# Node stage of a four-layer graph network on 128 partitions in place of 125, with x loaded transposed as 64 and 96 rows

## The chip, the cores and the metric

The kernel runs on one core of one Trainium2 chip. Time is device microseconds (us) of one execution; three runs of the kernel before took 11258.41, 11259.71 and 11264.47 us, and the median, 11259.71 us, is the time before.

## The reference

The input is `x`, 100000 nodes of 160 numbers (64 scalars and 32 vectors of three), 25000 edges sorted by their target node, and one attribute per node, `a`. Three layers do the same to every node and then add messages at the targets of edges; the fourth is an attention layer followed by a feed-forward network on every node.

```python
# layers 0 to 2, on all nodes (W_s 64x64, W_v 32x32), then messages of the edges
s = x0 @ W_s * a / sqrt(64);  v = einsum('nuc,uw->nwc', x1, W_v) * a / sqrt(32)
x = layernorm(x + concat(s, v) [+ messages at the targets])
# layer 3: attention over the edges, then for all nodes
x = x + concat(ps, pv)                 # projection of what the edges brought
s2, v2 = eq_ln(x)
sc = silu(s2 @ f1_ws ...); fv = (v2 @ f1_wv) * sigmoid(...)
out = layernorm(x + (x + concat(sc @ f2_ws, fv @ f2_wv) * a))
```

Only some 22000 of the nodes are targets of edges. The kernel therefore computes every node as if no edge led to it, keeps each layer's rows in a table in HBM, and later recomputes the targets alone.

## The kernel before, in words

The program (`program`, line 2568) has four parts, one behind the other: the weights are prepared; `all_nodes` (line 496) computes all nodes through all four layers; `edges_layer` (line 1077) runs three times, once per layer, over the edges; and the attention (`attention_edges`, `attention_softmax`, `attention_nodes`) works on the edges again and overwrites the rows of the targets in `out`.

`all_nodes` is the part that the change touches. `P = 125` partitions and `J = 2` rows per partition make a pass of 250 rows, which is called a lane here; `NODE_LANES = 8` lanes make a round of 2000 rows, and 100000 nodes are 50 rounds. The node arrays lie in HBM so that partition p owns 800 consecutive rows (`"(p r) f -> p r f"`), and a lane takes two neighbouring rows of each partition: a transfer has 125 rows of 2 x 164 numbers (1312 B) of a table, or of 2 x 160 numbers (1280 B) of `out`.

A lane goes through 50 steps. SyncE (SP) loads `x` three ways (`load_x`, line 573): transposed into `s0_t` (65 rows: the scalars, and a row of zeros at place MEAN) and `v0_t` (97 rows: the zeros and the vectors), 1000 B a row, and by rows into `z[:, 0]`. TensorE multiplies by the layer's weights (`multiply`, lines 818 and 820), VectorE adds the product to the row (`add`, line 666), ScalarE squares the row for its norm (`square_rows`, line 742), and TensorE turns the row for the next layer (`turn`, lines 801 and 802), which ScalarE copies out of PSUM (lines 731 and 732). After layer 2 comes the feed-forward network (`ffn_*` helpers, lines 171 to 340), and ScalarE finishes the output row (line 752). SP stores the tables of layers 1 and 2 (`store_table`, line 588); the ScalarE queue stores table 3 and `out` (lines 763 and 769). So a lane has five transfers on the SP queue and two on ScalarE's.

The order of the work is written out by hand. Each step has a begin in us in a list `order`, lane n is shifted by n times `part`, and each engine runs its steps sorted by their begin (`staggered`, line 57). A round is therefore planned at 8 x `part`, and every engine executes its own list strictly in that order, waiting on semaphores of the lane:

```python
part = 8.40
order = [("load", 0.0), ("sum0", 10.65), ("mean0", 11.22), ("mult0", 13.01), ("add0", 14.19), ...
         ("finish", 70.39), ("store_out", 71.77)]
```

The first step on VectorE that needs the load is `sum_x` (line 656), which waits until all three transfers of the lane have landed (`v.wait_ge(x_loaded[n], 48 * i + 48)`). Behind it on VectorE stands `normalize` (line 214) of another lane, for which TensorE waits with `ffn_turn` (line 312). The later stages use the same helpers with plans of their own: `part` is 17.05 in `attention_edges` (step `wide`, line 1866) and 10.60 in `attention_nodes` (line 2435), each with four lanes, 25 rounds, and 125 partitions. Each engine repeats the round with a loop, with a branch at its end (`run_rounds`, line 70).

Of the kernel before, what the change touches and what calls it, by code (L numbers as in the profile page):

```python
# [7 lines left out]
ALU = mybir.AluOpType  # L8
# [16 lines left out]
NODE_ROWS = P * J * NODE_LANES  # L25
# [116 lines left out]
def ffn_buffers(sb, w, turn_bank, hid_a, hid_b, out_bank, lanes=LANES):  # L142


    f = dict(w=w, turn_bank=turn_bank, hid_a=hid_a, hid_b=hid_b, out_bank=out_bank)
    for name, shape in (
            ("stats", [P, lanes, 4, 6]),
            ("moments", [P, lanes, 4, 2]),
            ("square", [P, lanes, 2]),
            ("wide", [P, lanes, 4]),  # L150
            ("root", [P, lanes, 4]),
            ("root_a", [P, lanes, 4]),
            ("sn", [P, lanes, J, S + 1]),
            ("vn", [P, lanes, J, V]),
            ("s_t", [128, lanes, W]),
            ("v_t", [128, lanes, W]),
            ("tanh", [128, lanes, W]),
            ("hid", [128, lanes, W]),
            ("hid_v01", [128, lanes, W]),
            ("hid_v2", [128, lanes, W]),  # L160
            ("y", [P, lanes, J, F]),
            ("y_stats", [P, lanes, J, 6]),
            ("y_moments", [P, lanes, J, 2]),
            ("y_wide", [P, lanes, J]),
            ("y_root", [P, lanes, J]),
    ):
        f[name] = sb("ffn_" + name, shape)
    return f
# [33 lines left out]
def ffn_root_attr(v, f, t, i, n, attr):  # L202

    v.wait_ge(t["pool"][n], count_at(t, i, "pool", "ffn_root"))
    v.tensor_tensor(f["root_a"][:, n, :].rearrange("p (k j) -> p k j", j=J),
                    f["root"][:, n, :].rearrange("p (k j) -> p k j", j=J),
                    attr.unsqueeze(1).broadcast_to([P, 2, J]), ALU.mult).then_inc(t["dve"][n], 1)
# [11 lines left out]
def ffn_gates(v, f, t, i, n):  # L219

    a, tanh = f["hid_a"](n), f["tanh"]
    v.wait_ge(t["act"][n], count_at(t, i, "act", "ffn_activated"))
    v.scalar_tensor_tensor(f["hid_v01"][:, n, :], tanh[:, n, :], 1.0, a[:, 0:W], ALU.add, ALU.mult)
    v.scalar_tensor_tensor(f["hid_v2"][0:S, n, :], tanh[0:S, n, :], 1.0, a[0:S, W:2 * W], ALU.add, ALU.mult
                           ).then_inc(t["dve"][n], 1)


def ffn_add(v, f, t, i, n, attr_of, u):

    b = f["out_bank"](n)  # L230
# [37 lines left out]
def ffn_roots(p, f, t, i, n):  # L268
    p.wait_ge(t["dve"][n], count_at(t, i, "dve", "ffn_widened"))
    gate(p, t)  # L270
    p.tensor_tensor(f["root"][:, n, :], f["wide"][:, n, :], f["w"]["half"][:, 0:2 * J], ALU.pow  # L271
                    ).then_inc(t["pool"][n], 1)


def ffn_out_roots(p, f, t, i, n):
    p.wait_ge(t["dve"][n], count_at(t, i, "dve", "out_widened"))
    gate(p, t)
    p.tensor_tensor(f["y_root"][:, n, :], f["y_wide"][:, n, :], f["w"]["half"][:, 0:J], ALU.pow
                    ).then_inc(t["pool"][n], 1)
# [11 lines left out]
def ffn_copy_turned(act, f, t, i, n):  # L291
    a = f["turn_bank"](n)
    act.wait_ge(t["pe"][n], count_at(t, i, "pe", "ffn_turned"))
    act.activation(f["s_t"][0:S + 1, n, :], a[0:S + 1, 0:W], ACT.Copy)
    act.activation(f["v_t"][0:V, n, :], a[0:V, W:2 * W], ACT.Copy).then_inc(t["act"][n], 1)


def ffn_activate(act, f, t, i, n):
    b = f["hid_b"](n)
    act.wait_ge(t["pe"][n], count_at(t, i, "pe", "ffn_hidden"))  # L300
    act.activation(f["hid"][:, n, :], b[:, 0:W], ACT.Silu)
    act.activation(f["tanh"][:, n, :], b[:, W:2 * W], ACT.Tanh, scale=0.5).then_inc(t["act"][n], 1)


def ffn_turn(pe, f, t, i, n):
    a = f["turn_bank"](n)
    pe.wait_ge(t["dve"][n], count_at(t, i, "dve", "ffn_normed"))
    gate(pe, t)
    pe.wait_ge(t["act"][n], count_at(t, i, "act", "ffn_scaled"))
    gate(pe, t)  # L310
    for j in range(J):
        pe.transpose(a[0:S + 1, j * P:(j + 1) * P], f["sn"][:, n, j, :], f["w"]["ident"][0:P, 0:P])  # L312
        ins = pe.transpose(a[0:V, W + j * P:W + (j + 1) * P], f["vn"][:, n, j, :], f["w"]["ident"][0:P, 0:P])  # L313
    ins.then_inc(t["pe"][n], 1)
# [14 lines left out]
def ffn_out(pe, f, t, i, n):  # L329
    b = f["out_bank"](n)  # L330
# [20 lines left out]
def prepare_weights(nc, sem, keep, sb, banks, inp, w):  # L351
# [7 lines left out]
    for name, shape in (("ident", [128, 128]), ("mod3", [V, 3]), ("half", [P, 16]), ("f2_s", [128, S]),  # L359
                        ("f1_s", [128, 256]), ("f1_v", [128, 256]), ("f2_v01", [128, V]), ("f2_v2", [128, F]),  # L360
                        ("proj_b", [P, S]),
                        *((f"{k}{l}", shape) for l in range(3) for k, shape in (
                            ("self_s", [128, S + 1]), ("self_v", [128, V + 2]), ("lin_s", [S + 1, 2 * S]),
                            ("lin_v", [V, V])))):
        w[name] = keep(name, shape)
# [45 lines left out]
    loads.append((w["proj_b"][:, :], inp["L3_gnn_proj_bs"].unsqueeze(0).broadcast_to([P, S])))  # L411
# [84 lines left out]
def all_nodes(nc, sem, sb, banks, inp, w, ffn, tables, out, nodes):  # L496
# [48 lines left out]
    s_t = sb("nodes_s_t", [128, lanes, W])  # L545
    v_t = sb("nodes_v_t", [128, lanes, W])
    sum0 = sb("nodes_sum0", [P, T])
    total = sb("nodes_square_total", [P, 3, T])
    root3 = sb("nodes_root3", [P, T])
    factor3 = sb("nodes_factor3", [P, T])  # L550
    offset3 = sb("nodes_offset3", [P, T])
    out_offset = sb("nodes_out_offset", [P, lanes, J])
    x3 = sb("nodes_x3", [P, T, X])
    xps = sb("nodes_xps", [P, T, S])
    u = sb("nodes_u", [P, T, F])
    res = sb("nodes_res", [P, T, F])
    out_view = out.rearrange("(p r) f -> p r f", p=P)
    table_view = [x.rearrange("(p r) f -> p r f", p=P) for x in tables]
# [5 lines left out]
    with nc.Block() as block:  # L564
        @block.sync
        def _(sp):
# [6 lines left out]
            def load_x(n, i):  # L573
# [25 lines left out]
        def _(p):  # L599
# [24 lines left out]
            def shift(n, i):  # L624
# [4 lines left out]
                                .broadcast_to([P, J, S]), ALU.add).then_inc(t["pool"][n], 1)  # L629
# [15 lines left out]
        def _(v):  # L645
# [12 lines left out]
            def add(l):  # L658
                def step(n, i):
# [64 lines left out]
        def _(act):  # L724
# [55 lines left out]
        def _(pe):  # L780
            prime(pe, t, "pe")
            pe.wait_ge(ready, 2)
            ident = w["ident"][0:P, 0:P]
# [10 lines left out]
            def turn(l):  # L794
                def turn_rows(n, i):
# [11 lines left out]
            def multiply(l):  # L807
                def multiply_rows(n, i):
# [268 lines left out]
def edges_layer(nc, sem, sb, banks, inp, w, e, index, tables, ordered, l, nodes, edges):  # L1077
# [48 lines left out]
    with nc.Block() as block:  # L1126
# [41 lines left out]
        def _(p):  # L1168
# [12 lines left out]
            def roots(n, i):  # L1181
# [8 lines left out]
                                w["half"][:, 0:2 * J].rearrange("p (s j) -> p s j", j=J).unsqueeze(3), ALU.pow  # L1190
# [468 lines left out]
def attention_edges(nc, sem, sb, banks, inp, w, e, index, table, kept, logits, edges):  # L1659
# [65 lines left out]
    with nc.Block() as block:  # L1725
# [35 lines left out]
        def _(p):  # L1761
# [534 lines left out]
def attention_nodes(nc, sem, sb, banks, inp, w, e, ffn, index, kept, probs, out, nodes, edges):  # L2296
# [39 lines left out]
    with nc.Block() as block:  # L2336
# [56 lines left out]
        def _(v):  # L2393
# [174 lines left out]
def program(nc, inp, out, nodes, edges, layers=4):  # L2568
    tables = [inp["rows0"]] + [nc.dram_tensor(f"table{l}", (nodes, ROW), F32).ap() for l in range(1, 4)]
# [4 lines left out]
    with ExitStack() as ctx:  # L2574
# [69 lines left out]
```

## Time and profile before

| | us |
|---|---|
| median of three runs | 11259.71 (11258.41 to 11264.47) |
| the profiled execution, by its span from the first to the last instruction | 11256.4 |
| node stage, from the first to the last instruction of `all_nodes` | 4574.3 |
| three edge layers with their weights and the index | 3422.5 |
| attention on edges with softmax | 2070.4 |
| attention on nodes | 1158.0 |

The profile gives the profiled execution's time as its span alone, 11256.4 us, which lies 3.3 us under the median of the runs.

Busy shares over the whole span are PE (TensorE matmuls) 81%, PEld (weight loads) 74%, DVE (VectorE) 72%, ACT (ScalarE) 40%, POOL (GpSimd) 47%. [...] A row of the waits view says which engine and line waited for which, us in total, how often, and the longest. A row of the timeline starts with the start and the length in us, and ends with the idle time ahead of it and what ended that.

### The profile page before, as it was taken

To read this page: it belongs to the slowest core of one execution; us is meant where nothing else is said; L and a number is where in the kernel's file an instruction comes from. 1 tells how busy PE (TensorE), PEld (TensorE's weight loads), DVE (VectorE), ACT (ScalarE), POOL (GpSimd) and SP (SyncE) were. 2 spreads that over 40 slices of the span, in tenths; PEclk is the share of its full clock that TensorE was granted. 3 is DMA by queue.
4 is the path that set the end of the run, shared out by engine and by line. 5 is a ranking of instruction groups with operands and counts; after the bars stand their busy time and mean duration, and the time that the engine had idled before them with its cause. 6 is when DMAs were issued, how large, how long until landed. Compare 5 with 4: busy or idle time off the path is not lost. (4 is left out here: it accounts for less than half of the span.)

```text
span 11256.4 us, 241883 instructions
## 1 busy us (share of the span) xinstructions
PE 9065.6 (81%) x58771; PEld 8278.3 (74%) x58771; DVE 8111.4 (72%) x40535; ACT 4477.8 (40%) x17107; POOL 5288.4 (47%) x6680
## 2 busy tenths in 40 slices
PE   6888888878877888799978877888588888749998
PEld 6777777777777777688866666777577777738888
DVE  5666666666666666688878887888688888877777
ACT  4555555555555555333322222333222222212222
POOL 3444444444444444577745554555444444423444
PEclk8888888888888888899999998999888888869999
DMA  2222222222222222233322222222111111111111
GB/s 68 87 87 86 87 88 87 87 87 87 87 87 86 87 87 87 68 77 77 77 61 67 68 68 58 57 57 57 38 39 39 40 39 40 39 32 52 54 54 47
DMA packets 988491, 753.89 MB, mean 67 GB/s; under 512 B 430970, under 2 KB 948478, under 8 KB 988048
## 3 DMA queue, kind: packets, MB, share of 16 engines
q1 hardware_dynamic: 719696, 458.16, 15.2%
q0 software_dynamic: 164352, 162.20, 6.0%
q10 hardware_dynamic: 104000, 129.62, 3.5%
q14 instruction: 409, 3.35, 0.1%
q8 instruction: 34, 0.56, 0.0%
HBM read 362.41 MB, written 392.80 MB: 67 GB/s over the span
## 5 line engine op out<-in xcount | busy, mean ns | idle before, releaser
L742 ACT ACTIVATE nodes_x<-nodes_z 125x161 f32<-125x161 f32 x2400 | 1005.7, 422 | 1379.9 <-DVE nodes_z L666 1377.7
L127 PE MATMUL bank<-ident 128*128 128x128 f32 x10000 | 1472.7, 296 | 97.1 <-PEq L889 58.7
L127 PEld LDWEIGHTS bank<-ident 128*128 128x128 f32 x10000 | 1410.2, 212 | 145.3 <-issue 59.3
L820 PE MATMUL bank<-self_v,nodes_v_t 128*125 128x98 f32 x4800 | 1172.5, 332 | 0.0
L818 PE MATMUL bank<-self_s,nodes_s_t 128*125 128x65 f32 x4800 | 990.1, 294 | 166.3 <-DVE ffn_y L233 158.7
L818 PEld LDWEIGHTS bank<-self_s,nodes_s_t 128*125 128x125 f32 x4800 | 895.1, 226 | 236.4 <-issue 214.1
L666 DVE SCALAR_TENSOR_TENSOR nodes_z<-bank,nodes_z 125x162 f32<-125x162 f32 x2400 | 811.3, 380 | 301.1 <-PE bank L820 296.8
L605 POOL TENSOR_SCALAR nodes_z<-nodes_sum 125x2 f32<-125x2 f32 x400 | 113.6, 284 | 1887.6 <-DVE nodes_sum L656 1887.6
L1209 POOL DMA_INDIRECT table<-edge_new,edge_into_now x600 | 732.8, 1221 | 566.2 <-issue 515.6
L820 PEld LDWEIGHTS bank<-self_v,nodes_v_t 128*125 128x125 f32 x4800 | 882.9, 230 | 0.0
L312 PE MATMUL bank<-ident,ffn_sn 125*65 125x125 f32 x800 | 267.9, 350 | 718.3 <-DVE ffn_sn L214 711.9
L656 DVE TENSOR_REDUCE nodes_sum<-nodes_z 125x2 f32<-125x322 f32 x400 | 195.5, 489 | 862.6 <-DMA nodes_z<-rows 862.5
L1177 POOL DMA_INDIRECT edge_rows<-table,edge_ends_now x416 | 520.0, 1250 | 597.1 <-DVE edge_carry L1062 531.3
L312 PEld LDWEIGHTS bank<-ident,ffn_sn 125*65 125x65 f32 x800 | 137.5, 172 | 765.5 <-issue 764.3
L1443 ACT ACTIVATE edge_sums<-bank 125x163 f32<-125x163 f32 x600 | 151.3, 304 | 1284.5 <-PE bank L1531 1284.5
L1177 POOL DMA_INDIRECT edge_rows<-rows,edge_ends_now x416 | 505.8, 1216 | 221.2 <-DVE edge_carry L1062 124.4
L1774 POOL DMA_INDIRECT att_edge_rows<-table,att_edge_ends_now x416 | 511.9, 1231 | 194.0 <-POOL att_edge_ends_now L1767 97.9
L233 DVE SCALAR_TENSOR_TENSOR ffn_y<-bank,nodes_z,nodes_u 125x160 f32<-125x160 f32 x800 | 270.5, 380 | 403.1 <-issue 228.3
L1294 DVE SCALAR_TENSOR_TENSOR edge_msg<-bank,edge_y,edge_msg 125x65 f32<-125x65 f32 x1800 | 509.7, 283 | 32.0
L801 PE MATMUL bank<-ident,nodes_z 125*65 125x125 f32 x1600 | 508.2, 333 | 1.4 <-DVE nodes_z L666 1.3
L802 PE MATMUL bank<-ident,nodes_z 125*97 125x125 f32 x1600 | 502.3, 330 | 0.0
L620 POOL TENSOR_SCALAR nodes_x<-nodes_z,nodes_factor,nodes_offset 125x161 f32<-125x161 f32 x800 | 377.3, 482 | 201.7 <-DVE nodes_offset L685 201.7
(496 smaller groups left out, 30584.9 us busy)
## 6 DMA issues: line engine op xcount, KB each, us to landing
table<-nodes_z SPq DMA_DIRECT2D x800, 160.2 KB
nodes_z<-rows SPq DMA_DIRECT2D x400, 160.2 KB
table<-nodes_z ACTq DMA_DIRECT2D x400, 160.2 KB
out<-nodes_res ACTq DMA_DIRECT2D x400, 156.2 KB
nodes_v_t<-x_t SPq DMA_DIRECT2D x400, 94.7 KB
edge_dst_row<-dst SPq DMA_DIRECT2D x300, 122.1 KB
ordered<-edge_new SPq DMA_DIRECT2D x200, 160.2 KB
edge_rows<-ordered SPq DMA_DIRECT2D x200, 160.2 KB
```

The lines of the kernel that those rows point to most:

```text
L127: pe.matmul(banks[2 * ((n + lead) % LANES) + odd][:, 0:128], w["ident"][:, :], w["ident"][:, :], start=True, stop=True)
L312: pe.transpose(a[0:S + 1, j * P:(j + 1) * P], f["sn"][:, n, j, :], f["w"]["ident"][0:P, 0:P])
L666: ins = v.scalar_tensor_tensor(z[:, l + 1, k, 0:A + 1], banks[2 + n % 2][0:P, o:o + A + 1], z[:, l, k, A:A + 1], z[:, l, k, 0:A + 1], ALU. ...
L742: ins = act.activation(x3[:, k, :], z[:, l + 1, k, 0:X], ACT.Square, bias=z[:, l + 1, k, MEAN:MEAN + 1], scale=-1.0, accum_out=total[:, l, ...
L801: pe.transpose(banks[n % 2][0:S + 1, j * P:(j + 1) * P], z[:, l, k, 0:VS], ident)
L802: ins = pe.transpose(banks[n % 2][0:V + 1, W + j * P:W + (j + 1) * P], z[:, l, k, MEAN:X], ident)
L818: pe.matmul(banks[2 + n % 2][0:P, o:o + VS], xs[:, n, c], w[f"self_s{l}"][:, :], start=True, stop=True)
L820: ins = pe.matmul(banks[2 + n % 2][0:P, o + MEAN:o + A + 1], xv[:, n, c], w[f"self_v{l}"][:, :], start=False, stop=True, skip_group_check= ...
L1177: p.indirect_dma_start(e["rows"][:, n, side, j, :], None, source, bass.IndirectOffsetOnAxis(ap=e["ends_now"][:, side, k:k + 1], axis=0)).t ...
L1209: p.indirect_dma_start(target, bass.IndirectOffsetOnAxis(ap=e["into_now"][:, k:k + 1], axis=0), e["new"][:, n, j, :], None, bounds_check=n ...
L1294: v.scalar_tensor_tensor(scalars, bank[0:P, o:o + 1 + S], y, scalars, ALU.mult, ALU.add)
L1774: p.indirect_dma_start(e["rows"][:, n, side, j, :], None, table, bass.IndirectOffsetOnAxis(ap=e["ends_now"][:, side, k:k + 1], axis=0)).th ...
```

## The change

The node stage gets its own partition count, 128, and the node arrays are padded from 100000 to 100352 rows, which are 49 rounds of 2048 rows. Partition p now owns 784 rows. Tables 0 to 3 and `out` are padded in HBM, and the host cuts `out` back to 100000 rows. The edge stages stay at 125 partitions. The transposed load leaves out the row of zeros, which the buffers already hold from a memset at the start. The lane plan (`order`, `part`) is unchanged, and so are the number and kind of instructions of a lane.

```diff
 NODE_LANES = 8
-NODE_ROWS = P * J * NODE_LANES
+NP = 128
+NW = NP * J
+NODE_ROWS = NP * J * NODE_LANES
...
-def ffn_buffers(sb, w, turn_bank, hid_a, hid_b, out_bank, lanes=LANES):
+def ffn_buffers(sb, w, turn_bank, hid_a, hid_b, out_bank, lanes=LANES, rows=P):
...
-    z = sb("nodes_z", [P, 4, T, ROW])
-    s0_t = sb("nodes_s0_t", [128, lanes, W])
-    v0_t = sb("nodes_v0_t", [128, lanes, W])
+    z = sb("nodes_z", [NP, 4, T, ROW])
+    s0_t = sb("nodes_s0_t", [128, lanes, NW])
+    v0_t = sb("nodes_v0_t", [128, lanes, NW])
...
-    out_view = out.rearrange("(p r) f -> p r f", p=P)
-    table_view = [x.rearrange("(p r) f -> p r f", p=P) for x in tables]
+    out_view = out.rearrange("(p r) f -> p r f", p=NP)
+    table_view = [x.rearrange("(p r) f -> p r f", p=NP) for x in tables]
...
-                sp.dma_start(s0_t[0:VS, n, :].rearrange("f (j p) -> f j p", j=J), x_t[0:VS, rows, :]
+                sp.dma_start(s0_t[0:S, n, :].rearrange("f (j p) -> f j p", j=J), x_t[0:S, rows, :]
                              ).then_inc(x_loaded[n], 16)
-                sp.dma_start(v0_t[0:V + 1, n, :].rearrange("f (j p) -> f j p", j=J), x_t[MEAN:X, rows, :]
+                sp.dma_start(v0_t[1:V + 1, n, :].rearrange("f (j p) -> f j p", j=J), x_t[VS:X, rows, :]
                              ).then_inc(x_loaded[n], 16)
...
-                    act.activation(s_t[0:VS, n, :], banks[n % 2][0:S + 1, 0:W], ACT.Copy)
-                    act.activation(v_t[0:V + 1, n, :], banks[n % 2][0:V + 1, W:2 * W], ACT.Copy
+                    act.activation(s_t[0:VS, n, :], banks[n % 2][0:S + 1, 0:NW], ACT.Copy)
+                    act.activation(v_t[0:V + 1, n, :], banks[n % 2][0:V + 1, NW:2 * NW], ACT.Copy
...
-            all_nodes(nc, sem, place(phase), banks, inp, w, ffn, tables, out, nodes)
+            all_nodes(nc, sem, place(phase), banks, inp, w, ffn, tables, out, padded)
...
-    rows0 = np.zeros((x.shape[0], ROW), np.float32)
+    rows0 = np.zeros((-(-nodes // NODE_ROWS) * NODE_ROWS, ROW), np.float32)
...
-    arrays["x_t"] = np.ascontiguousarray(rows0[:, 0:X].reshape(P, -1, X).transpose(2, 1, 0))
+    arrays["x_t"] = np.ascontiguousarray(rows0[:, 0:X].reshape(NP, -1, X).transpose(2, 1, 0))
...
-    return run_bass_kernel_spmd(nc, [arrays], core_ids=[0]).results[0]["out"]
+    return run_bass_kernel_spmd(nc, [arrays], core_ids=[0]).results[0]["out"][:nodes]
```

The feed-forward helpers take the partition count and the width from their buffers (`f["rows"]`, `f["cols"]`), so that `attention_nodes` keeps 125 and 250. A transposed row of a lane is 2 x 128 numbers, 1024 B.

## Rows read from the trace of the kernel before

**Rows 1.** Windows by stage: the node stage; the columns are named in the first line.
```profile
core 0: us, PE busy (x) PEld busy (x) DVE busy (x) ACT busy (x) POOL busy (x), PEclk, DMA share, GB/s
30.80:4605.10 4574.30, 3660.09 (x22528) 3479.43 (x22528) 2814.70 (x14409) 2550.62 (x10002) 1952.60 (x3600) 0.82 0.28 86
```

**Rows 2.** Line 656, first VectorE step on a load: duration, count, first and last start.
```profile
L656 DVE TENSOR_REDUCE nodes_sum<-nodes_z x400: 481/489/491, 56.3 to 4560.9; 125x2 f32<-125x322 f32 x134
```

**Rows 3.** Waits from 1000 to 4000 us: us in total, times, longest.
```profile
DVE nodes_sum L656 <- DMA nodes_z<-rows: 562.6, 219, 4.4
PE bank L312 <- DVE ffn_sn L214: 476.9, 204, 4.0
DVE ffn_y L233 <- issue: 158.6, 33, 5.5
```

**Rows 4.** DMA view from 1000 to 4000 us: queue, packets, MB, share of 16 engines.
```profile
DMA packets 219197, 260.74 MB, mean 87 GB/s; under 512 B 10343, under 2 KB 219031, under 8 KB 219031
...
q1 hardware_dynamic: 150028, 173.38, 19.0%
q10 hardware_dynamic: 69003, 86.00, 8.8%
q14 instruction: 166, 1.36, 0.1%
```

**Rows 5.** DMA view of the first 30 us, the loads of the weights.
```profile
q1 hardware_dynamic: 2054, 0.33, 5.9%
...
f_s<-L_gnn_f_ws SPq DMA_DIRECT2D x1, 32.0 KB
proj_b<-L_gnn_proj_bs SPq DMA_DIRECT2D x1, 31.2 KB
```

**Rows 6.** SP's issues of nodes_z, 1000 to 4000 us: shortest/median/longest in ns.
```profile
L588 SPq DMA_DIRECT2D table<-nodes_z x530: 285/443/1680, 1003.6 to 3989.8; - x177
L582 SPq DMA_DIRECT2D nodes_z<-rows x266: 2067/5873/7249, 995.7 to 3992.2; - x133
```

**Rows 7.** Timeline of VectorE and TensorE around one lane.
```profile
2004.91 0.49 DVE L656 TENSOR_REDUCE nodes_sum<-nodes_z 125x2 f32<-125x322 f32 x1 [1.35 <-DMA nodes_z<-rows]
...
2006.14 0.29 PE L312 MATMUL bank<-ident,ffn_sn 125*65 125x125 f32 x1 [0.59 <-DVE ffn_sn L214]
...
2011.97 0.13 DVE L678 SCALAR_TENSOR_TENSOR nodes_z<-nodes_z,nodes_square_total 125x2 f32<-125x2 f32 x1
...
2013.22 0.41 PE L820 MATMUL bank<-self_v,nodes_v_t 128*125 128x98 f32 x2
...
2016.04 0.49 DVE L656 TENSOR_REDUCE nodes_sum<-nodes_z 125x2 f32<-125x322 f32 x1 [3.94 <-DMA nodes_z<-rows]
...
2017.25 0.19 PEld L312 LDWEIGHTS bank<-ident,ffn_sn 125*65 125x65 f32 x1 [3.78 <-issue]
```

**Rows 8.** Windows at the granted clock's changes, columns as in Rows 1.
```profile
2002.29:2015.94 13.65, 10.75 (x80) 9.87 (x78) 7.39 (x41) 9.40 (x37) 4.92 (x9) 1.00 0.31 99
2015.94:2022.77 6.83, 5.49 (x27) 5.52 (x27) 5.19 (x27) 2.92 (x12) 4.06 (x9) 0.50 0.18 57
```

**Rows 9.** Timeline at the end of a round.
```profile
1027.33 0.16 DVE L198 SCALAR_TENSOR_TENSOR ffn_wide<-ffn_moments,ffn_square 125x2 f32<-125x2 f32 x1
1031.84 0.68 DVE L233 SCALAR_TENSOR_TENSOR ffn_y<-bank,nodes_z,nodes_u 125x160 f32<-125x160 f32 x2 [4.35 <-issue]
...
1032.90 0.66 PE L818 MATMUL bank<-self_s,nodes_s_t 128*125 128x65 f32 x2 [3.34 <-DVE ffn_y L233]
```

**Rows 10.** Timeline of issues: a weight, a lane's first load, a store by ScalarE.
```profile
8.52 0.60 SPq L417 DMA_DIRECT2D raw_f_ws<-L_gnn_f_ws  x1
...
47.95 0.31 SPq L578 DMA_DIRECT2D nodes_s_t<-x_t  x1
...
2004.20 0.27 ACTq L763 DMA_DIRECT2D table<-nodes_z  x1
```

**Rows 11.** One VectorE line of each attention stage: first and last start.
```profile
L1866 DVE SCALAR_TENSOR_TENSOR att_wide<-att_edge_rows,att_diff x100: 161/161/164, 8069.8 to 9943.4; 125x4 f32<-125x4 f32 x100
...
L2435 DVE RECIPROCAL dest_inverse<-dest_inverse x100: 244/246/254, 10117.2 to 11223.8; 125x16 f32<-125x16 f32 x100
```

More of the change, by code:

```diff
@@ L139 @@
 FFN_POOL = ["ffn_root", "out_root"]
-def ffn_buffers(sb, w, turn_bank, hid_a, hid_b, out_bank, lanes=LANES):
-    f = dict(w=w, turn_bank=turn_bank, hid_a=hid_a, hid_b=hid_b, out_bank=out_bank)
+def ffn_buffers(sb, w, turn_bank, hid_a, hid_b, out_bank, lanes=LANES, rows=P):
+    wide = rows * J
+    f = dict(w=w, turn_bank=turn_bank, hid_a=hid_a, hid_b=hid_b, out_bank=out_bank, rows=rows, cols=wide)
     for name, shape in (
[L147 to L165, printed above, removed]
+            ("stats", [rows, lanes, 4, 6]),
+            ("moments", [rows, lanes, 4, 2]),
+            ("square", [rows, lanes, 2]),
+            ("wide", [rows, lanes, 4]),
+            ("root", [rows, lanes, 4]),
+            ("root_a", [rows, lanes, 4]),
+            ("sn", [rows, lanes, J, S + 1]),
+            ("vn", [rows, lanes, J, V]),
+            ("s_t", [128, lanes, wide]),
+            ("v_t", [128, lanes, wide]),
+            ("tanh", [128, lanes, wide]),
+            ("hid", [128, lanes, wide]),
+            ("hid_v01", [128, lanes, wide]),
+            ("hid_v2", [128, lanes, wide]),
+            ("y", [rows, lanes, J, F]),
+            ("y_stats", [rows, lanes, J, 6]),
+            ("y_moments", [rows, lanes, J, 2]),
+            ("y_wide", [rows, lanes, J]),
+            ("y_root", [rows, lanes, J]),
     ):
@@ L206, in ffn_root_attr @@
                     f["root"][:, n, :].rearrange("p (k j) -> p k j", j=J),
-                    attr.unsqueeze(1).broadcast_to([P, 2, J]), ALU.mult).then_inc(t["dve"][n], 1)
+                    attr.unsqueeze(1).broadcast_to([f["rows"], 2, J]), ALU.mult).then_inc(t["dve"][n], 1)
 def ffn_normalize(v, f, t, i, n, xs):
@@ L228, in ffn_add @@
 def ffn_add(v, f, t, i, n, attr_of, u):
-    b = f["out_bank"](n)
+    b, P = f["out_bank"](n), f["rows"]
     v.wait_ge(t["pe"][n], count_at(t, i, "pe", "ffn_out"))
@@ L270, in ffn_roots @@
     gate(p, t)
-    p.tensor_tensor(f["root"][:, n, :], f["wide"][:, n, :], f["w"]["half"][:, 0:2 * J], ALU.pow
+    p.tensor_tensor(f["root"][:, n, :], f["wide"][:, n, :], f["w"]["half"][0:f["rows"], 0:2 * J], ALU.pow
                     ).then_inc(t["pool"][n], 1)
@@ L277, in ffn_out_roots @@
     gate(p, t)
-    p.tensor_tensor(f["y_root"][:, n, :], f["y_wide"][:, n, :], f["w"]["half"][:, 0:J], ALU.pow
+    p.tensor_tensor(f["y_root"][:, n, :], f["y_wide"][:, n, :], f["w"]["half"][0:f["rows"], 0:J], ALU.pow
                     ).then_inc(t["pool"][n], 1)
@@ L305, in ffn_turn @@
 def ffn_turn(pe, f, t, i, n):
-    a = f["turn_bank"](n)
+    a, P, W = f["turn_bank"](n), f["rows"], f["cols"]
     pe.wait_ge(t["dve"][n], count_at(t, i, "dve", "ffn_normed"))
@@ L329, in ffn_out @@
 def ffn_out(pe, f, t, i, n):
-    b = f["out_bank"](n)
+    b, P = f["out_bank"](n), f["rows"]
     pe.wait_ge(t["dve"][n], count_at(t, i, "dve", "ffn_gated"))
@@ L357, in prepare_weights @@
     sums_made = sem("column_sums_made")
-    for name, shape in (("ident", [128, 128]), ("mod3", [V, 3]), ("half", [P, 16]), ("f2_s", [128, S]),
+    for name, shape in (("ident", [128, 128]), ("mod3", [V, 3]), ("half", [128, 16]), ("f2_s", [128, S]),
                         ("f1_s", [128, 256]), ("f1_v", [128, 256]), ("f2_v01", [128, V]), ("f2_v2", [128, F]),
-                        ("proj_b", [P, S]),
+                        ("proj_b", [128, S]),
                         *((f"{k}{l}", shape) for l in range(3) for k, shape in (
@@ L410, in prepare_weights @@
     loads.append((f2b[S:S + 1, :], inp["L3_gnn_f2_bs"].unsqueeze(0)))
-    loads.append((w["proj_b"][:, :], inp["L3_gnn_proj_bs"].unsqueeze(0).broadcast_to([P, S])))
+    loads.append((w["proj_b"][:, :], inp["L3_gnn_proj_bs"].unsqueeze(0).broadcast_to([128, S])))
     with nc.Block() as block:
@@ L541, in all_nodes @@
                "ffn_out": ("dve", "ffn_added"), "hidden": ("dve", "ffn_gated")}
-    z = sb("nodes_z", [P, 4, T, ROW])
-    s0_t = sb("nodes_s0_t", [128, lanes, W])
-    v0_t = sb("nodes_v0_t", [128, lanes, W])
[L545 to L556, printed above, removed]
-    out_view = out.rearrange("(p r) f -> p r f", p=P)
-    table_view = [x.rearrange("(p r) f -> p r f", p=P) for x in tables]
+    z = sb("nodes_z", [NP, 4, T, ROW])
+    s0_t = sb("nodes_s0_t", [128, lanes, NW])
+    v0_t = sb("nodes_v0_t", [128, lanes, NW])
+    s_t = sb("nodes_s_t", [128, lanes, NW])
+    v_t = sb("nodes_v_t", [128, lanes, NW])
+    sum0 = sb("nodes_sum0", [NP, T])
+    total = sb("nodes_square_total", [NP, 3, T])
+    root3 = sb("nodes_root3", [NP, T])
+    factor3 = sb("nodes_factor3", [NP, T])
+    offset3 = sb("nodes_offset3", [NP, T])
+    out_offset = sb("nodes_out_offset", [NP, lanes, J])
+    x3 = sb("nodes_x3", [NP, T, X])
+    xps = sb("nodes_xps", [NP, T, S])
+    u = sb("nodes_u", [NP, T, F])
+    res = sb("nodes_res", [NP, T, F])
+    out_view = out.rearrange("(p r) f -> p r f", p=NP)
+    table_view = [x.rearrange("(p r) f -> p r f", p=NP) for x in tables]
     x_t = inp["x_t"]
@@ L628, in shift @@
                 p.tensor_tensor(xps[:, tiles(n), :], x3[:, tiles(n), 0:S], w["proj_b"][:, :].unsqueeze(1)
-                                .broadcast_to([P, J, S]), ALU.add).then_inc(t["pool"][n], 1)
+                                .broadcast_to([NP, J, S]), ALU.add).then_inc(t["pool"][n], 1)
             def double(n, i):
@@ L1189, in roots @@
                 p.tensor_tensor(e["root"][:, n, :, :].unsqueeze(3), e["rows"][:, n, :, :, Q:Q + 1],
-                                w["half"][:, 0:2 * J].rearrange("p (s j) -> p s j", j=J).unsqueeze(3), ALU.pow
+                                w["half"][0:P, 0:2 * J].rearrange("p (s j) -> p s j", j=J).unsqueeze(3), ALU.pow
                                 ).then_inc(t["pool"][n], 1)
@@ L1790, in roots @@
                 gate(p, t)
-                p.tensor_tensor(root[:, n, :], wide[:, n, :], w["half"][:, 0:12], ALU.pow
+                p.tensor_tensor(root[:, n, :], wide[:, n, :], w["half"][0:P, 0:12], ALU.pow
                                 ).then_inc(t["pool"][n], 1)
@@ L1797, in step @@
                     gate(p, t)
-                    p.tensor_tensor(h_root[:, n, :], h_wide[:, n, :], w["half"][:, 0:J], ALU.pow
+                    p.tensor_tensor(h_root[:, n, :], h_wide[:, n, :], w["half"][0:P, 0:J], ALU.pow
                                     ).then_inc(t["pool"][n], 1)
@@ L2450, in add_bias @@
                 one(v.tensor_tensor(base[:, n, :, 0:S], kept_x3(n)[:, :, 0:S],
-                                    w["proj_b"][:, :].unsqueeze(1).broadcast_to([P, J, S]), ALU.add), n)
+                                    w["proj_b"][0:P, :].unsqueeze(1).broadcast_to([P, J, S]), ALU.add), n)
             def add_projected(n, i):
@@ L2568, in program @@
 def program(nc, inp, out, nodes, edges, layers=4):
-    tables = [inp["rows0"]] + [nc.dram_tensor(f"table{l}", (nodes, ROW), F32).ap() for l in range(1, 4)]
+    padded = inp["rows0"].shape[0]
+    tables = [inp["rows0"]] + [nc.dram_tensor(f"table{l}", (padded, ROW), F32).ap() for l in range(1, 4)]
     ordered = [None] + [nc.dram_tensor(f"ordered{l}", (edges, ROW), F32).ap() for l in (1, 2)]
```

31 lines of the change are left out of this document (16 added, 15 removed).

## The prediction

> **What bounds the kernel now.** I read the windows by stage first. The node stage takes 4574 of 11256 us, and no engine fills it: PE 3660 us (80%) at a mean clock of 0.82, DVE 2815, ACT 2551, POOL 1953 [rows 1]. Nothing else in the program changes shape, so the whole question is this stage's pace. `sum_x` starts 400 times from 56.3 to 4560.9 us, so a lane takes 4504.6 / 399 = 11.29 us [rows 2], where the written plan has 8.40. The waits say what ends last. Over 3000 us (265 lanes), DVE stands 562.6 us, 2.12 a lane, at `sum_x` for the load, and PE stands 476.9 us at `ffn_turn` for the `normalize` that sits behind `sum_x` on DVE [rows 3]. The one line shows how: DVE has all its work of a lane done at 2012.10 and idles to 2016.04; PE is out of work from 2013.63 until 2017.25 [rows 7]. The long idle also costs clock: the 6.83 us that follow run at 0.50, where the 13.65 us ahead ran at 1.00 [rows 8].
>
> Why is the load late, with the DMA engines at 0.28? Because few of the 16 carry it. Data packets of a lane have 1000, 1280 or 1312 B; what is under 512 B must be bookkeeping. There are 10343 such, 39 a lane, and ScalarE's queue has 69003 / 265.3 = 260 packets a lane for two transfers of 125 rows: 250 and 10, so five each [rows 4]. If each engine taking part ends with one small packet, a transfer of 125 rows runs on 5 engines. The weight loads bear that out: 20 transfers of 64, 96 or 128 rows, one of 125 and two single rows are 704 + 768 + 128 + 125 + 2 = 1727 data packets, and the queue has 2054; the 327 left are 20 x 16 + 5 + 1 + 1 [rows 5]. So 64, 96 and 128 rows run on 16 engines. On SP's queue 39 - 10 = 29 a lane remain; three 125-row transfers take 15 and leave 14 for the two of 65 and 97 rows together [rows 4]. A packet takes 0.19 x 16 x 3000 / 150028 us = 61 ns [rows 4]. An engine that carries a share of all five 125-row transfers has 5 x 25 x 61 ns = 7.6 us of data per lane at the least. SP shows the backlog: issuing the rows of `z` holds it 5.87 us in the median, up to 7.25, against 0.29 for the shortest store of the same size [rows 6].
>
> How the 14 divide, the rows don't tell. [...]
>
> **The change part by part.** *Transfers.* At 128, 64 and 96 rows each engine gets 5 x 8 + 4 + 6 = 50 packets a lane, 3.05 us at 61 ns, so no engine can hold an 8 us lane. The wait at `sum_x` goes (-2.12 a lane on DVE), and with it most of the cold PE. What lies between load and `sum_x` in the plan is 10.65 us; the first load, with nothing in its way, was issued at 47.95 and used at 56.3, 8.4 us with the old split [rows 2, 10], so it is on time. Issuing: a spread transfer held SP 0.60 us where it found 64 rows, an ACT store 0.27 [rows 10]. Between nothing and +0.33 for each: SP 5 x 0.60 = 3.0 us a lane, idle otherwise; ACT 2551 / 400 = 6.38 us [rows 1] plus 2 x 0.27 to 2 x 0.60, so 6.9 to 7.6. I take the upper end, nearest by shape, and it still lies under PE below: nothing, and up to +0.3 a lane at the range's upper end if ACT's waits leave no slack.
>
> *Work per lane.* The instructions are the same; widths of 250 become 256, transposes and weight loads 125 become 128. After a stall, at full clock, PE ran one lane's whole list from 2006.14 to 2013.63, 7.49 us; DVE ran its own from 2004.91 to 2012.10, 7.19 us [rows 7]. PE's scales by at most 128/125: 7.67 us. DVE's rows keep their lengths but for two of 250 columns; 7.2. So PE is late next, with DVE and ACT close behind.
>
> *Per round.* DVE pauses 4.35 us at the loop's branch, and PE 3.34 with it [rows 9]; 33 times in 3000 us, 4.81 in the mean [rows 3]. Today part of this hides in the wait for the load, which falls away in that lane. Without that cover it is paid in full: +4.35. PE's idle is as long as the ones that dropped the clock, so I add one cold stretch, half of 6.83 us: +3.4 [rows 8].
>
> *Sum.* Round 8 x 7.67 + 4.35 + 3.4 = 69.1 us, 8.64 a lane. 49 rounds are 392 lanes, 391 intervals: 3378 us, against 4504.6. Head (56.3 us) and tail (from 4560.9 to 4605.1) stay, as do the other stages, whose gathers and 125-row transfers are untouched. Padding of 352 rows is inside the 49 rounds. 11256.4 - 1126 = 10130 us of span; the median of the runs lies 3.3 above the profiled span, so 10134.
>
> Bounds of the lane: 7.67 if neither branch pause nor cold stretch costs anything (9754 us); 9.17 if only the wait itself goes, 11.29 - 2.12, and PE stays as cold as now (10340).
>
> **The rivals.** *The hand-written order keeps more slack than that (a new wait).* With strict order on each engine, small waits of DVE for PE, PE for ACT, stay. The attention stages run at (9943.4 - 8069.8) / 99 = 18.93 us against a plan of 17.05, and (11223.8 - 10117.2) / 99 = 11.18 against 10.60 [rows 11]: 1.11 and 1.05 times the plan. 8.40 x 1.11 = 9.32 gives 391 x 9.32 = 3644, so 10399 us. For it: the same helpers, the same kind of plan. Against it: the lanes of 7.2 to 7.5 us in the trace [rows 7], where those waits are inside.
>
> *The transfers don't set the pace.* SP's queue is in order, and the load may come late because stores ahead of it wait. Then only one round of 50 goes: 391 x 11.29 = 4414, 11169 us. Against it: SP hangs in the issue of `z` itself, not ahead of it [rows 6].
>
> *Slower: instruction loading meets the data.* The DVE's pause at the branch goes with 8 KB packets on queue 14, 166 in 33 rounds, five a round [rows 4]. Today 125-row data sits on 5 engines; spread, it is on all 16, and these packets may queue behind it. If each of the five waited as long as SP's longest issue, 7.25 us [rows 6], a round would be 69.1 + 36 = 105 us, 391 / 8 x 105 = 5132, so 11887 us. It decides once a round exceeds 8 x 4504.6 / 391 = 92.2 us, a pause of 27 us in place of 4.35. Against it: backlog is what makes waits long, and 3 us of data per lane makes none. [...]
>
> **How the numbers follow.** Forecast (8.0 to 9.2 a lane) 0.77; the order's slack (9.2 to 10) 0.15; one round only 0.05; slower 0.03. The range runs from 8.0 a lane, a little under the 8.22 that a round has with the pause and without the cold stretch (3128 us of intervals, 9883), to 9.32 plus ACT's issue cost of 0.25, 9.57 (3742, 10497). Below it I leave some 0.06, above it some 0.13. A measurement of this kernel tells apart about 0.2%, 22 us. Faster 0.96 (the first three, less a little), within 0.2% 0.01, slower 0.03.
>
> **What would show it.** Right: `sum_x` about every 8.6 us, 392 times; no wait for a load to speak of at line 656; SP's issue of `z` under 1 us; ScalarE's queue at 2 x (128 + 16) = 288 packets a lane; the clock of the stage above 0.9; DVE's pause of 4 to 5 us once a round, now uncovered; other stages within 10 us. Wrong: a lane above 9.3 with waits spread over DVE, PE and ACT (the order), a wait for the load that stays (transfers), or a pause at the branch beyond 10 us (instructions). Should other stages move by more than 20 us, the sum's frame fails.

## The result, and the profile after

The changed kernel takes 9833.29 us in the median of four runs (9831.89 to 9846.19) against 11262.09 (11258.41 to 11266.68) for the kernel before on the same chip: a ratio of 0.8735, with a 95% interval of 0.8725 to 0.8745. It is faster by 1429 us; the forecast was 1126, and the time lies 50 us below the low end of the range (9883). The profiled execution has a span of 9844.5 us at a mean granted clock of 0.933.

The first transfer behind the node stage is issued at 3187.6 us in place of 4606.1:

```profile
4606.06 0.31 SPq L958 DMA_DIRECT2D src_rows<-src  x1
```

```profile
3187.60 0.33 SPq L962 DMA_DIRECT2D src_rows<-src  x1
```

What follows takes 9844.5 - 3187.6 = 6657 us against 11256.4 - 4606.1 = 6650, so the frame of the sum held: the gain is all in the node stage.

The windows of the changed kernel, columns as in [rows 1] (PEclk is the granted TensorE clock, 1.00 its full speed): the node stage to the end of its last computation, the stretch from the first to the last `sum_x`, one ten-microsecond stretch behind a round's end, and the stretch up to the next one.

```profile
26.00:3184.30 3158.30, 2988.96 (x22088) 2861.46 (x22087) 2733.78 (x14129) 2501.19 (x9802) 1931.17 (x3528) 0.96 0.40 125
51.70:3144.60 3092.90, 2955.59 (x21876) 2832.49 (x21876) 2689.54 (x13966) 2477.90 (x9721) 1910.18 (x3492) 0.95 0.40 126
2008.40:2018.60 10.20, 9.54 (x44) 9.55 (x45) 6.43 (x35) 5.03 (x19) 4.42 (x9) 0.50 0.16 58
2018.60:2134.70 116.10, 111.16 (x854) 105.88 (x852) 104.52 (x542) 96.88 (x381) 74.51 (x136) 1.00 0.42 134
```

PE is busy for 2989 of 3158 us (95%, before 80%) and the clock of the stage is 0.96 (before 0.82) [rows 1]. Half speed has not gone, but from 500 to 3000 us it is now a stretch behind a loop's end, of 10 us at the longest and none in some rounds: 5.4 us a round in the mean. `sum_x` starts 392 times from 51.7 to 3144.6 us: 3092.9 / 391 = 7.91 us a lane, against 11.29 [rows 2].

Line 660 of the changed kernel (line 656 before): duration in ns, count, first and last start.

```profile
L660 DVE TENSOR_REDUCE nodes_sum<-nodes_z x392: 477/482/490, 51.7 to 3144.6; 128x2 f32<-128x322 f32 x196
```

Its waits from 500 to 3000 us (us in total, times, longest). The load, 562.6 us in 3000 before [rows 3], does not appear among them. What is left on the path are the loop's branch (the view calls it "issue": the engine waited for nothing that the profile shows) and PE's wait behind it.

```profile
DVE ffn_y L237 <- issue: 132.4, 39, 3.5
...
PE bank L822 <- DVE ffn_y L237: 109.7, 39, 2.9
DVE nodes_z L670 <- PE bank L824: 67.2, 100, 1.3
```

Its DMA view from 500 to 2900 us, which answers to [rows 4], with one issue row (KB each, median us from issue to landing).

```profile
DMA packets 277294, 305.35 MB, mean 127 GB/s; under 512 B 34032, under 2 KB 277104, under 8 KB 277104
...
q10 hardware_dynamic: 87552, 100.90, 11.6%
q14 instruction: 190, 1.56, 0.2%
...
nodes_z<-rows SPq DMA_DIRECT2D x304, 164.0 KB, 2.6
```

304 lanes have 34032 small packets, 112 a lane, which is 7 x 16: every transfer of a lane runs on 16 engines. The small packets, here and in the kernel before, have 4 B and last 9 ns in the median. The data packets under way at once bear out that they count the engines: from 500 to 3000 us the commonest number above none was 16 in the changed kernel (10.5% of the time) and 5 in the kernel before (46%), and in the runs below 14 with 126 rows (11%) and one with 127 (90%). The changed kernel's first load of 64 rows ends in 16 packets of 4 B (49.63 to 49.90 us), and the one of 96 rows in another 16 (50.27 to 50.55 us). ScalarE's queue has 87552 / 304 = 288 packets a lane, 2 x (128 + 16) to the packet. SP's issues of `z` and of the stores in the changed kernel, shortest/median/longest in ns:

```profile
L592 SPq DMA_DIRECT2D table<-nodes_z x632: 349/360/365, 506.8 to 2994.9; - x158
L586 SPq DMA_DIRECT2D nodes_z<-rows x317: 349/354/361, 501.6 to 2996.8; - x159
```

`z` held SP 5873 ns in the median before [rows 6]; now no issue is held, and a spread transfer costs some 0.07 us more to issue than the shortest of before (0.29), not up to the 0.33 allowed for.

### The profile page after: what moved, and what is told of

Same layout as the page of the kernel before. It is cut to its first block and busy times, and to the rows that moved or that the text cites. A ratio compares the mean times of both kernels' runs of the same rounds, so it can differ in the third digit from the quotient of the medians.

```text
span 9844.5 us, 239871 instructions
## 1 busy us (share of the span) xinstructions
PE 8404.7 (85%) x58323; PEld 7674.5 (78%) x58323; DVE 8019.7 (81%) x40247; ACT 4426.4 (45%) x16907; POOL 5264.7 (53%) x6608
## 5 line engine op out<-in xcount | busy, mean ns | idle before, releaser
L746 ACT ACTIVATE nodes_x<-nodes_z 128x161 f32<-128x161 f32 x2352 | 983.8, 422 | 355.9 <-DVE nodes_z L670 353.0
L824 PE MATMUL bank<-self_v,nodes_v_t 128*128 128x98 f32 x4704 | 1024.4, 301 | 0.0
L822 PE MATMUL bank<-self_s,nodes_s_t 128*128 128x65 f32 x4704 | 872.6, 269 | 135.6 <-DVE ffn_y L237 132.0
L822 PEld LDWEIGHTS bank<-self_s,nodes_s_t 128*128 128x128 f32 x4704 | 779.8, 202 | 180.8 <-issue 156.4
L670 DVE SCALAR_TENSOR_TENSOR nodes_z<-bank,nodes_z 128x162 f32<-128x162 f32 x2352 | 796.0, 380 | 120.3 <-PE bank L824 105.9
L824 PEld LDWEIGHTS bank<-self_v,nodes_v_t 128*128 128x128 f32 x4704 | 758.6, 203 | 0.0
L624 POOL TENSOR_SCALAR nodes_x<-nodes_z,nodes_factor,nodes_offset 128x161 f32<-128x161 f32 x784 | 367.3, 479 | 194.4 <-DVE nodes_offset L689 194.4
L1300 DVE SCALAR_TENSOR_TENSOR edge_msg<-bank,edge_y,edge_msg 125x32 f32<-125x32 f32 x1800 | 454.0, 252 | 0.0
L746 ACT ACTIVATION_READ_ACCUMULATOR nodes_x<-nodes_z 128x1 f32 x2352 | 447.6, 190 | 0.0
L275 POOL TENSOR_TENSOR ffn_root<-ffn_wide,half 128x4 f32<-128x4 f32 x392 | 394.6, 1007 | 70.9 <-DVE ffn_wide L202 55.6
```

Source lines behind the costliest of these rows:

```text
L624: ins = p.tensor_scalar(x3[:, k, :], z[:, 3, k, 0:X], factor3[:, k:k + 1], offset3[:, k:k + 1], ALU.mult, ALU.add)
L746: ins = act.activation(x3[:, k, :], z[:, l + 1, k, 0:X], ACT.Square, bias=z[:, l + 1, k, MEAN:MEAN + 1], scale=-1.0, accum_out=total[:, l, ...
L822: pe.matmul(banks[2 + n % 2][0:NP, o:o + VS], xs[:, n, c], w[f"self_s{l}"][:, :], start=True, stop=True)
L824: ins = pe.matmul(banks[2 + n % 2][0:NP, o + MEAN:o + A + 1], xv[:, n, c], w[f"self_v{l}"][:, :], start=False, stop=True, skip_group_check ...
L1300: ins = v.scalar_tensor_tensor(mv, bank[0:P, 1 + S:97], y, mv, ALU.mult, ALU.add)
```

## The experiments

All times are medians; every ratio is against the kernel before on the same chip. Windows of experiments are 500 to 3000 us unless said otherwise.

### The split load alone

```diff
 # kernel before: 125 partitions, 50 rounds
-sp.dma_start(s0_t[0:VS, ...], x_t[0:VS, ...])
-sp.dma_start(v0_t[0:V + 1, ...], x_t[MEAN:X, ...])
+sp.dma_start(s0_t[0:S, ...], x_t[0:S, ...])
+sp.dma_start(v0_t[1:V + 1, ...], x_t[VS:X, ...])
```

The trace of before shows how the 14 small packets of its two transposed loads divide. The 65 rows of the first lane end in 13 packets of 4 B, from 49.11 to 49.41 us, when 67 packets of 1000 B have started, the 65 and two of the 97; the rows of `z` begin at 49.86 us. So the 65 rows ran on 13 engines, 5 packets on each, and the 97 rows, with the one small packet that is left, on one. If that engine also carries its shares of the 65 rows and of the five 125-row transfers, it has 97 + 5 + 125 = 227 packets a lane; 64 and 96 rows on 16 engines each would put 4 + 6 on it in place of 97 + 5.

> The kernel before (125 partitions, 50 rounds) with one edit: x is loaded transposed as 64 and 96 rows, without the row of zeros. Theory A, the DMA engine with the most packets sets the lane: it loses 97 + 5 packets of 227 and gets 4 + 6, so 135 a lane; at 11.29 us / 227 = 50 ns each (61 by the mean packet) that is 6.7 to 8.2 us, near PE's list of 7.2; lane 7.7 to 8.6, 9830 to 10190 us. Theory B, the five engines of the 125-row transfers set it and the 97 rows only add to them evenly: lane above 10.5, over 10940 us. Theory C, the partitions and the rounds themselves: no change, 11260.

Measured: 10170.8 us, ratio 0.9033 (0.9017 to 0.9048), as theory A had it. The lane is (3470.8 - 52.1) / 399 = 8.57 us.

```profile
L656 DVE TENSOR_REDUCE nodes_sum<-nodes_z x400: 477/487/491, 52.1 to 3470.8; 125x2 f32<-125x322 f32 x134
L588 SPq DMA_DIRECT2D table<-nodes_z x582: 283/288/292, 503.8 to 2990.2; - x194
L582 SPq DMA_DIRECT2D nodes_z<-rows x292: 274/285/687, 499.8 to 2992.5; - x146
  DVE nodes_sum L656: 91.2, 94
```

Two rows fewer of x, and nothing else, take away 1091 of the 1429 us and SP's stall at `z`. A wait for the load stays, 91.2 us in 292 lanes. So the transfers set the pace, and it was how they fall on engines: the bytes of a lane hardly changed (2000 fewer of 978000 by the packets' sizes).

### 128 rows with the old load

```diff
 # changed kernel
-sp.dma_start(s0_t[0:S, ...], x_t[0:S, ...])
-sp.dma_start(v0_t[1:V + 1, ...], x_t[VS:X, ...])
+sp.dma_start(s0_t[0:VS, ...], x_t[0:VS, ...])
+sp.dma_start(v0_t[0:V + 1, ...], x_t[MEAN:X, ...])
```

> The changed kernel (128 partitions, 49 rounds) with the x load as it was, 65 and 97 rows with the row of zeros. Theory A: the engine that takes all 97 rows has 40 + 5 + 97 = 142 packets a lane, 7.1 us at 50 ns, 8.7 at 61: lane 7.9 to 8.7, 9830 to 10150 us. Theory B: the 128-row transfers are what counts, 9833 within 0.3%. Theory C2, the load of x on few engines is what counts by itself: lane near 11, about 11050.

Measured: 9889.64 us, ratio 0.878 (0.8762 to 0.8797), theory A again; the lane is 8.03 us, and DVE waits 29.4 us in 78 cases for the load. In this trace 78% of those packets of the transposed load that start 30 ns or more behind the one before start 42 or 43 ns behind it, and just one data packet was under way for 40% of the time: the 97 rows go one behind the other. So 128 rows alone bring 1372 us, the split alone 1091, both 1429. The parts don't add: each relieves the same crowded engine, and once it is below the pace of TensorE the other has little left to give.

### 126 and 127 rows

```diff
 # changed kernel
-NP = 128
+NP = 126      # and 127; 50 rounds
...            # two operands of GpSimd are cut to NP rows with it
```

In the runs above 125 rows ran on 5 engines, the transposed loads of 65 and 97 rows on 13 and one, and 64, 96 and 128 rows on 16. Each of these counts is the largest number up to 16 that divides the rows; theory A below carries that on to 126 (14 x 9) and 127.

> The changed kernel at 126 partitions in the node stage (50 rounds of 2016 rows, padded to 100800). Theory A: a transfer of 126 rows runs on 14 engines, each 45 packets of the five and up to 10 of x: no bound; PE's list is 126/128 as long; lane 7.8 to 7.9, 399 intervals, 9845 to 9890 us. Rival: what counts is 128 rows and the lost round: 10500 or more.

> The changed kernel at 127 partitions in the node stage (50 rounds of 2032 rows, padded to 101600). Theory A: 127 has no divisor up to 16 but 1, so each of the five transfers by rows runs on one engine: 5 x 127 + 10 = 645 packets a lane on one engine, 32 us at 50 ns, 39 at 61; 399 intervals, 19500 to 22400 us. Rival, rows are dealt out evenly or the count of partitions itself matters: as with 126, 9840 to 9900.

126 rows: 9903.05 us, ratio 0.8792 (0.8774 to 0.881), lane 7.92 us, which is 13 us above the range expected: the lane is no shorter than with 128 rows (7.91), and there is one round more. 127 rows: 20904.0 us in one run, lane (14142.9 - 58.1) / 399 = 35.30 us. Waits and DMA view at 127 rows:

```profile
DVE nodes_sum L660 <- DMA nodes_z<-rows: 1822.7, 70, 32.9
```

```profile
DMA packets 58595, 70.17 MB, mean 28 GB/s; under 512 B 2595, under 2 KB 58553, under 8 KB 58553
```

One row more than 126 makes the whole program 2.1 times as long. The small packets count the engines: 2595 / (2500 / 35.30) = 37 a lane, that is 5 x 1 + 2 x 16; at 126 rows they were 32220 / (2500 / 7.92) = 102, that is 5 x 14 + 32. So a transfer of 126 rows ran on 14 engines and one of 127 rows on a single one, and the pattern of the counts holds for both. It is shown for the sizes run here alone.

From the counts the lane of before can be rebuilt. In the trace of before a packet takes in the median 56 ns with 1312 B, 55 with 1280, 46 with 1000 and 9 with the four bytes at a transfer's end. At 127 rows one engine carries all 4 x 127 table rows, all 127 rows of the output and 10 packets of x: 508 x 56 + 127 x 55 + 10 x 46 ns = 35.9 us, measured 35.3. In the kernel before, the engine that takes all 97 rows carries 100 x 56 + 25 x 55 + 102 x 46 = 11.7 us of a lane of 11.29; with the two x loads spread evenly over seven engines each the fullest would have 100 x 56 + 25 x 55 + 24 x 46 = 8.1 us and could not have held the lane. Both estimates are 2 to 4% above the lane. No view shows the engines one by one, but the trace has the start and length of every packet. From 500 to 3000 us a data packet was under way at every moment in the kernel before, and just one for 15% of the time; at 127 rows also at every moment, and just one for 90%; in the changed kernel there was none for 42%. Of the packets of the transposed load, just one was under way for 36% of the time before and for 1% in the changed kernel. So an engine was full, and the 97 rows went through one engine, not seven.

### More work for TensorE, more work for VectorE

```diff
 # changed kernel: the scalar product of layer 0 is done twice
-pe.matmul(banks[2 + n % 2][0:NP, o:o + VS], xs[:, n, c], w[f"self_s{l}"][:, :], ...)
+for _ in range(1 if l else 2):
+    pe.matmul(banks[2 + n % 2][0:NP, o:o + VS], xs[:, n, c], w[f"self_s{l}"][:, :], ...)
```

```diff
 # changed kernel, another run: the output's statistics are taken twice
+if f["rows"] == NP:
+    v.bn_stats(f["y_again"][:, n, j, :], f["y"][:, n, j, :])
```

> The changed kernel with TensorE work added: the first product of layer 0 (line 822) is done twice per pass, overwriting itself, two more weight loads and matmuls a lane, 0.20 us each in the trace, 0.40 us a lane. If PE's list sets the lane (7.2 us of contiguous matmuls): +0.4 a lane, 391 x 0.4 = 156, near 9990 us. If DVE's list sets it: under +0.1 a lane, 9835 to 9870.

> The changed kernel with VectorE work added: each statistic of the output rows (line 246) is taken once more into a buffer that nobody reads, two instructions a lane, 0.22 us from start to start in the trace, 0.45 us a lane. If DVE's list sets the lane: +0.45, 391 x 0.45 = 176, near 10010 us. If PE's does and DVE has slack: under +0.1 a lane, 9835 to 9875. Both engines together at their limit: both additions are paid for the most part.

TensorE: 10083.6 us (10080.36 to 10086.84), ratio 0.8952 (0.8934 to 0.897), 250 us more than the changed kernel, where a TensorE-bound lane was put at 156. The trace says why: seven lanes of a round grow by 0.4 us, the one with the pause among them, as a TensorE-bound lane should, and the one behind the pause by 2.2, from 9.3 to 11.5 us. Half-clock time is now 9.8 us a round in place of 5.4, since nearly every round has the long stretch:

```profile
2026.20:2036.50 10.30, 9.61 (x45) 9.62 (x46) 6.45 (x36) 5.03 (x19) 3.92 (x8) 0.50 0.15 54
2036.50:2094.50 58.00, 55.83 (x437) 53.71 (x436) 49.07 (x255) 46.80 (x181) 35.50 (x64) 1.00 0.42 129
```

VectorE: 10033.9 us (10030.61 to 10037.18), ratio 0.8907 (0.889 to 0.8925). The added instructions last 0.32 us each, but the next one starts after 0.23, so they add 0.45 us a lane; the node stage grew by 3322.1 - 3184.3 = 138 us, 0.35 a lane, with half-clock time up from 5.4 to 6.8 us a round. So VectorE had 0.1 to 0.2 us of slack a lane, and TensorE none: most of both additions is paid, and VectorE is close behind TensorE. (Of the 191 us between the two profiled spans the other 53 came in the attention on edges, whose code this run leaves alone; their cause stays open.)

```profile
L248 DVE BATCH_NORM_STATS2 ffn_y_again<-ffn_y x784: 307/320/331, 107.5 to 3318.9; 128x6 f32<-128x160 f32 x196
```

### The loop's pause taken away, in all three kernels

```diff
-with eng.Fori(1, rounds) as i:
+with eng.bass.Fori(1, rounds, engines=OrderedEngineSet([eng.engine]), hint_back_edge=True) as i:
```

This edit is called the hint, and the prefetch, below. In the trace of the changed kernel with it each of the five engines has 168 instructions BRANCH_PREFETCH_HINT, as many as `run_rounds` has branches there, 840 in all: 240711 instructions in place of 239871. First the changed kernel:

> [...] If the pause of 3.1 us on DVE and the cold stretch behind it are the loading of instructions: the round of 63.25 us falls to 8 x 7.2 = 57.6, 48 times, 9833 - 270 = 9560 us. If the pause is something else, or the hint does nothing: 9833 within 0.3%.

Measured: 9610.79 us (9604.8 to 9613.83), ratio 0.8532 (0.8517 to 0.8546): 222 us under the changed kernel, and the fastest of all; 51 us more than the 9560 expected. Its windows, the first from the first to the last `sum_x`, the second one round, columns as in [rows 1]:

```profile
51.60:2901.40 2849.80, 2844.52 (x21875) 2717.72 (x21874) 2703.89 (x13966) 2483.37 (x9721) 1917.13 (x3492) 1.00 0.45 137
...
2031.10:2089.11 58.01, 58.01 (x451) 55.48 (x449) 55.78 (x290) 51.10 (x201) 39.52 (x72) 1.00 0.45 138
```

DVE's gap at the branch, from the end of the branch to its next instruction, falls from 3.07 to 0.20 us in the mean. From 500 to 2900 us no stretch at half clock is left, and PE is busy in every microsecond of the round shown (VectorE in 96% of them). The mean round from 500 us on is 58.05 us, 7.256 a lane; in the changed kernel it is 63.22. The queue of the instruction loads, q14 with 190 packets in the changed kernel above, has none from 500 to 2900 us:

```profile
q1 hardware_dynamic: 206398, 220.93, 32.3%
q10 hardware_dynamic: 95328, 109.86, 12.6%
issues: line engine op xcount, KB each, median us to landing
```

The pause was thus the loading of instructions: it goes from 3.07 to 0.20 us as q14 goes from 190 packets to none. Its price was 63.22 - 58.05 = 5.17 us a round. The pause is 2.87 of them; the 2.30 left are put down to the 5.4 us at half clock behind it, which this kernel does not have without the pause.

Then the kernel before:

> The kernel before with the same hint on its loops. If a DMA engine sets its lane of 11.29 us, the pause of 4.4 us a round lies in the shadow of the wait for the load and nothing is won: 11263 within 0.5%. If the pause was paid on top of the wait: 50 x 4.4 = 220 less, 11040 us.

Measured: 11294.31 us (11283.46 to 11301.62), ratio 1.0027 (1.0017 to 1.0036), as expected if a DMA engine sets the lane. The gap falls to 0.20 us here too, and nothing is won: DVE waits longer for the load instead (568.8 us, against 474.3 in the same window before).

```profile
DVE nodes_sum L657 <- DMA nodes_z<-rows: 568.8, 221, 4.1
```

Last the kernel with the split load alone:

> The kernel before with x loaded as 64 and 96 rows, still 125 rows a tile in 50 rounds, and its loops' jumps back prefetched. It asks what 128 rows are worth once neither the x load nor the loop's pause stands in the way. Theory A: TensorE's list alone sets the lane, and it costs in proportion to the rows: the round of the changed kernel with the prefetch was 58.05 us at 128 rows, 7.256 a lane, so 7.09 at 125, and 400 x 7.09 = 2835 us against 392 x 7.256 = 2844; no pause of DVE over 0.3 us, no stretch at half clock; 9590 to 9625 us, the same as the changed kernel with the prefetch (9611). Theory B: the transfers of 125 rows that are left (u, table and result rows) still crowd five engines: 5 x 25 packets at 61 ns are 7.6 us, so a lane of 7.6 to 7.8, load waits as in the kernel with the split load alone (91 us in 2500) or more, 9790 to 9880 us. Theory C: the list's length doesn't depend on the rows (fixed cost an instruction): 7.256 x 400 = 2902, 9670 us.

Measured: 9863.38 us (9858.9 to 9866.36), ratio 0.8758 (0.8744 to 0.8773); theory B. The lane is (3146.4 - 52.8) / 399 = 7.75 us at a clock of 1.00, and the load is late again in every second lane:

```profile
DVE nodes_sum L657 <- DMA nodes_z<-rows: 166.1, 174, 1.8
```

The five engines that carry all 125-row transfers have 100 x 56 + 25 x 55 + 10 x 46 ns = 7.4 us of packets a lane, and four or more data packets were under way for 99% of the time. Lanes of 7.1 stand beside lanes of 8.4 in this trace. So with TensorE's list at 7.26 even this small crowding counts: 128 rows save 9863 - 9611 = 252 us. The round less is part of that, an estimated 8 x 7.26 = 58 us if a lane costs the same at either size, as the run with 126 rows suggests.

## Why the prediction was right, and where it was wrong

*Cause and mechanism: right.* Too few DMA engines carried the lane's transfers. The split load alone (1091 us) and 128 rows alone (1372 us) both show it, and so do the packet counts, SP's issues, and the wait at `sum_x`, each as "What would show it" had them.

*The failed step: the terms of the round.* The sum was 8 x 7.67 + 4.35 + 3.4 = 69.1 us; the round measured 63.22, and the run without the pause splits it:

| term of a round | forecast | measured | over 391 / 8 rounds |
|---|---|---|---|
| eight lanes of PE's list | 61.4 | 58.05 | -162 us |
| DVE's pause and the cold stretch | 7.75 | 5.17 | -126 us |

Together 288 us, which is the whole miss in the span (10130 - 9844.5 = 286). The median misses by 15 more, 11 of them because the profiled execution was the slowest of the four.

*Why 7.67 was too long.* "PE ran one lane's whole list from 2006.14 to 2013.63" took the length of a list that began right behind a stall and ended with its last product drained [rows 7]. Two more places of that same lane in the trace of before:

```profile
2006.49 0.27 PE L313 MATMUL bank<-ident,ffn_vn 125*96 125x125 f32 x1
2006.73 0.40 PE L818 MATMUL bank<-self_s,nodes_s_t 128*125 128x65 f32 x2
...
2010.06 0.59 PE L322 MATMUL bank<-ffn_s_t,f_s 128*128 128x250 f32 x2
2010.48 0.58 PE L323 MATMUL bank<-ffn_s_t,f_s 128*128 128x250 f32 x2
```

And the same pairs in the changed kernel, with the first product of the next lane:

```profile
2059.01 0.27 PE L317 MATMUL bank<-ident,ffn_vn 128*96 128x128 f32 x1
2059.12 0.34 PE L822 MATMUL bank<-self_s,nodes_s_t 128*128 128x65 f32 x2
...
2062.31 0.60 PE L326 MATMUL bank<-ffn_s_t,f_s 128*128 128x256 f32 x2
2062.74 0.59 PE L327 MATMUL bank<-ffn_s_t,f_s 128*128 128x256 f32 x2
...
2069.49 0.62 PE L326 MATMUL bank<-ffn_s_t,f_s 128*128 128x256 f32 x2
```

From a line's start to its next start a lane of the changed kernel takes 2069.49 - 2062.31 = 7.18 us. In the lane of before, the step from line 313 to 818 takes 0.24 us where 0.11 is enough, and the last pair was counted at its full 0.41 although products of this kind follow each other after 0.25. And the factor 128/125 went on the whole list, while a wide product lengthens only from 0.42 to 0.43 us and the transposes follow each other after 0.11 us in both.

*The pause.* It was paid in full, uncovered, as said. But its size was taken from before, 4.35 us in the line shown and 4.81 in the mean, and it fell to 3.38 in the line below and 132.4 / 39 = 3.39 in the mean (3.07 of it from the branch to the next instruction):

```profile
2073.09 0.68 DVE L237 SCALAR_TENSOR_TENSOR ffn_y<-bank,nodes_z,nodes_u 128x160 f32<-128x160 f32 x2 [3.38 <-issue]
...
2074.16 0.41 PE L822 MATMUL bank<-self_s,nodes_s_t 128*128 128x65 f32 x2 [2.76 <-DVE ffn_y L237]
```

The range's low end, 8.0 a lane, was set just under the lane with the old pause and the old list (8.22), so it fell short by both.

*The cold stretch.* One a round was assumed; it came in most rounds, lasted 5.4 us a round in the mean in place of 6.83, and cost 2.30 us by the difference above, not 3.4. That the pause causes it is shown: without it the clock does not drop from 500 to 2900 us.

*The rivals.* The order's slack: the same order, planned at 8.40, ran at 7.256 without a pause, so it holds back hardly 0.08 us a lane (7.256 - 7.18). Only one round less: refuted by the split load alone, which keeps 50 rounds. Slower by instruction loads that meet spread data: the opposite; gaps at the branch are 5.30 us in the mean with the split load alone (five crowded engines), 4.47 before and 3.07 where all is spread. That shorter data queues make shorter pauses fits this, but the rows don't say which engines the instruction loads use, and with 128 rows and the old x load, one crowded engine, the gap is 3.06 too. So why the pause fell stays open.

## What to carry to other kernels

Count a transfer's small packets to see on how many DMA engines it runs, and choose its rows by that: here 125 rows ran on 5 engines, 126 on 14, 127 on one, and 64, 96 and 128 on 16. When a wait is about to vanish, measure the next engine's list from one start of a line to its next in a stretch without waits, not from the first start to the last end behind a stall. Then ask what the vanished wait was covering: the loop's pause was worth nothing in the kernel before and 222 us in the one after.

## What the runs showed that was not expected

With the hint the loop's instruction loads are gone from 500 to 2900 us (190 packets to none), and with them the half-clock stretch, though the list of instructions is the same but for the hint. A pause of DVE of 3 us costs 5.2 us a round, and TensorE runs 5.4 us a round at a granted clock of 0.50 behind it. And the two parts of the change, each alone, save 1091 and 1372 us where both together save 1429.
